# Attention and expert layer on one core: who makes the second norm of each batch

### What does this kernel compute?

```python
def reference(x, ctx, ...):
    # attention: 16 heads of 16 features, a relative bias added to the scores
    x = x + attention(_layernorm(x), ctx, ctx, Wq, bq, Wk, bk, Wv, bv, rel_emb)
    # the second norm: its output feeds router, experts and shared expert
    x = x + ffn(_layernorm(x), gate_w, Wg, Wu, Wd, Ws_g, Ws_u, Ws_d)
    return x

def _layernorm(x, axis=-1, eps=1e-05):
    m = jnp.mean(x, axis=axis, keepdims=True)
    v = jnp.var(x, axis=axis, keepdims=True)
    return (x - m) / jnp.sqrt(v + eps)
```

### What does the change do?

The instruction that makes x2 = (x1 - mean) * inverse root, one of 128x256 elements for each batch, leaves VectorE and is issued by GpSimd: behind the two subtractions of maxima and ahead of everything else of the step. Its waits stay the same: for the inverse root, for the transposes of the x2 before, and for the split of the x2 before. In the last batches, where VectorE had three such instructions between those of the shared expert, they are left out there and made by GpSimd's ordinary steps.

```diff
@@ gpsimd
+            def second_norm(b, s):
+                pool.wait_ge(rstd2, b + 1)
+                wait(pool, x2t_done, b - 1)
+                wait(pool, x2w_done, b - 1)
+                pool.tensor_scalar(x2[s % 2][:, :], x1[s % 2][:, :], mv2[s % 2][:, 0:1], rs2[s % 2][:, 0:1],
+                                  ALU.subtract, ALU.mult).then_inc(x2_done, 1)
+
             def split_words(b, s):
                 pool.wait_ge(x2_done, b + 1)
@@ gpsimd, body
                 if live(b + 1):
                     less_max(b + 1, s + 1, 3)
+                if live(b - 2):
+                    second_norm(b - 2, s - 2)
                 if s % 2 == 0:
@@ vector
-            def second_norm(b, s):
-                dve.wait_ge(rstd2, b + 1)
-                wait(dve, x2t_done, b - 1)
-                wait(dve, x2w_done, b - 1)
-                dve.tensor_scalar(x2[s % 2][:, :], x1[s % 2][:, :], mv2[s % 2][:, 0:1], rs2[s % 2][:, 0:1],
-                                  ALU.subtract, ALU.mult).then_inc(x2_done, 1)
-
@@ vector, body
                     add_bias_and_max(b + 1, s + 1, 1)
-                if live(b - 2):
-                    second_norm(b - 2, s - 2)
                 if isinstance(b, int) and b == -3:
@@ vector, last_batches
                 probs_out(b, s, 1)
-                second_norm(b - 2, s - 2)
                 normalise(b - 1, s - 1)
...
                 steps.tokens_lo(1, 1)
-                second_norm(b - 1, s - 1)
                 steps.hidden_lo(0, 0, 0)
...
                 steps.hidden_lo(0, 0, 3)
-                second_norm(b, s)
                 steps.product(1, 0)
```

### What does the profiler show before the change?

One profiled execution on the slowest core, in us unless ns is written; L12 is line 12 of the kernel. 1 busy time (PEld: TensorE's weight loads), 2 busy tenths in 40 slices (PEclk: granted clock), 3 DMA queues, 4 the chain that ended last, 5 costly groups with the idle time before them and its releaser, 6 DMA issues.

```text
span 2587.1 us, 61373 instructions
## 1 busy us (share of the span) xinstructions
PE 2542.6 (98%) x19988; PEld 2184.4 (84%) x19988; DVE 1947.5 (75%) x6955; ACT 1565.0 (60%) x3467; POOL 1521.5 (59%) x1689
## 2 busy tenths in 40 slices
PE   8999999999999999999999999999999999999997
PEld 7888888888888888888888878888888888888886
DVE  8999999999999986785555556666666666666664
ACT  7899999999999994433333334444444444444443
POOL 6888888888888860000000136666666666666764
PEclk9999999999999999999999999999999999999999
DMA  4233333333333324222322346666666666666654
GB/s 130 86 98 94 90 95 94 98 90 91 97 94 94 90 79 161 84 93 98 97 97 97 106 106 121 121 120 115 116 117 117 118 120 118 120 122 121 121 96 53
DMA packets 330500, 270.16 MB, mean 104 GB/s; under 512 B 154096, under 2 KB 300912, under 8 KB 330096
## 3 DMA queue, kind: packets, MB, share of 16 engines
q1 hardware_dynamic: 279968, 198.91, 28.0%
q0 software_dynamic: 49152, 67.14, 16.0%
q10 hardware_dynamic: 1104, 0.79, 0.1%
HBM read 130.44 MB, written 102.76 MB: 90 GB/s over the span
## 4 chain that ended last, share of the span: by engine, by line
PE 83%; DVE 10%; issue 4%; ACT 2%; DMA 1%; POOL 0%; DVEq 0%; SPq 0%; ACTq 0%; POOLq 0%
PE bank L1170 36%; PE quad L1190 12%; PE quad L473 8%; PE quad L1194 6%; PE bank L449 4%; PE quad L495 4%; PE quad L413 4%; PE quad L484 3%; PE quad L427 3%; DVE sc L796 3%; PE quad L507 2%; DVE nbias L1457 1%; PE quad L404 1%; PE quad L438 1%; ACT hhi L1286 1%
## 5 line engine op out<-in xcount | busy, mean ns | idle before, releaser
L1170 PE MATMUL bank<-xhi,whi 128*128 128x512 f32 x1536 | 600.7, 391 | 9.8 <-DVE nbias L1457 9.7
L1170 PE MATMUL bank<-xhi,wlo 128*128 128x512 f32 x1536 | 598.5, 390 | 0.0
L1170 PE MATMUL bank<-xlo,whi 128*128 128x512 f32 x1536 | 598.2, 389 | 0.0
L1126 POOL DMA_INDIRECT out<-yo,idx x256 | 418.7, 1635 | 239.7 <-DVE yo L1484 166.3
L1106 POOL DMA_INDIRECT inp<-normed_rows,idx x256 | 294.8, 1152 | 421.8 <-DVE xlo L1432 307.5
L1190 PE MATMUL quad<-wd_parts,hhi 128*128 128x512 f32 x1536 | 528.2, 398 | 0.0
L1286 ACT ACTIVATE hhi<-nbias 128x512 fp32r<-128x512 f32 x384 | 242.9, 632 | 393.4 <-DVE nbias L1457 393.3
L1464 DVE TENSOR_TENSOR hlo<-nbias,hhi 128x512 fp32r<-128x512 f32 x384 | 265.9, 692 | 270.4 <-ACT hhi L1286 270.4
L1280 ACT ACTIVATE nbias<-bank 128x512 f32<-128x512 f32 x384 | 228.8, 596 | 379.7 <-PE bank L1170 379.7
L796 DVE CUSTOM_DVE_ANT_0 sc<-bank,nbias 128x128 f32<-128x128 f32 x2048 | 451.8, 286 | 4.5 <-PE bank L449 3.4
L1194 PE MATMUL quad<-wd_parts,hlo 128*128 128x256 f32 x1536 | 369.1, 281 | 0.0
(11 more groups left out here) (114 smaller groups left out, 4150.9 us busy)
## 6 DMA issues: line engine op xcount, KB each, us to landing
xt<-in_x SPq DMA_DIRECT2D x128, 128.0 KB, 2.7
ct<-in_ctx SPq DMA_DIRECT2D x64, 256.0 KB, 3.5
x_rows<-x SPq DMA_DIRECT2D x128, 128.0 KB, 3.1
normed_rows<-x2w SPq DMA_DIRECT2D x128, 128.0 KB, 1.7
normed_rows_transposed<-x2T SPq DMA_DIRECT2D x128, 128.0 KB, 2.0
inp<-normed_rows_transposed SPq DMA_DIRECT2D x32, 512.0 KB, 5.5
res<-x_rows SPq DMA_DIRECT2D x32, 512.0 KB, 5.0
out<-yo SPq DMA_DIRECT2D x32, 512.0 KB, 3.4
```

The costliest lines, as they stand in the source:

```text
L1126: pool.indirect_dma_start(out=out_rows, in_=yo[q % 2][:, r, :], in_offset=None, out_offset=bass.IndirectOffsetOnAxis(ap=idx_e[es][:, q * R ...
L1170: last = pe.matmul(bank[:, :], w[k][ws][:, c * F + f * P:c * F + (f + 1) * P], x[s][:, c, :], start=m == 0, stop=m == len(parts) - 1)
```

### What were the times without the change?

| | |
|---|---|
| median of 3 runs | 2586.72 us (2585.0 to 2589.19) |
| the profiled execution's own time | 2588.89 us |
| its span in the profile | 2587.1 us |
| mean granted TensorE clock | 0.996 of full |
| busy over the span: TensorE, VectorE, ScalarE, GpSimd | 98%, 75%, 60%, 59% |

### Did it help?

The edit cost 1.5% of the run time.

| | before | after |
|---|---|---|
| median of 4 runs | 2587.34 us (2585.0 to 2589.19) | 2625.04 us (2622.02 to 2632.06) |
| ratio | | 1.0148, 95% interval 1.0136 to 1.016 |
| span of the profiled execution | 2587.1 us | 2620.2 us |
| start of the experts' first gather in the span | 1458.0 us | 1482.1 us |
| from there to the end | 1129.1 us | 1138.1 us |

The change makes the kernel 1.5% slower.

A forecast was written before the change was run, and what follows sets the result against it. TensorE's chain of waits was taken to bound the attention phase, with VectorE following. VectorE's relief counted as nothing; a late norm on GpSimd, about 0.15 us a pair over 64 pairs, added 10 us: 2596 us, range 2564 to 2618.

The forecast's parts named there:

- the size of the norm on GpSimd: Attention phase, GpSimd: estimated 0.5 to 0.7 us a batch, from the 128x256 addition at 0.74 us with one tensor read less.
- The work fits in total: Attention phase, GpSimd: some 1.15 us a batch idle, mostly waiting for VectorE's statistics (0.87 us), has room for the norm.
- 0.1 to 0.3 us late in every second batch, 10 us in all: Norm behind the long context subtraction ends 408.4 to 408.6, TensorE transposes from 408.32; about 0.15 us a pair, 64 pairs.
- Statistics come sooner and give part of it back: Attention phase: the lighter VectorE delivers statistics some 0.2 us earlier, which recovers part of the norm's lateness.
- VectorE follows TensorE, so its relief is worth little: Attention phase: the chain of waits runs through TensorE alone, so removing VectorE's 0.82 us norm is worth little by itself.
- the gaps between TensorE's groups: Attention phase: closing them gives at most about 0.15 us a batch, 20 us in all; if VectorE sets the pace, 2567 us.

### Why was the prediction wrong?

The measured outcome: the time rose from 2587.3 to 2625.0 us. The prediction said slower, 2596 us, at most 2618 us. Its direction and the kind of wait that it named were right; one term was mis-sized, two readings built on that term fell with it, and what the change gives and costs elsewhere was counted as nothing.

**Main cause.** The norm takes 1.23 us on GpSimd, and x2 stands at the end of a stretch of GpSimd's work without a gap, so that TensorE waits for x2 in every second batch (64 times, 28.2 us over the whole kernel; before the change once, 1.1 us). With the norm cut to its subtraction (the multiplication left out), 0.615 us in the same place and order, two such waits were left (1.8 us) and the kernel took 2579.1 us: the further 0.61 us of the instruction makes 46 us, the whole loss and more. With the full 1.23 us but placed ahead of the two subtractions, so that x2 comes about 2 us sooner, it took 2598.0 us and TensorE's matmuls waited for x2 not once.

In the attention phase alone, by the start of the experts' first gather: VectorE's relief with the short norm gives 13.7 us, the long norm ahead of the subtractions takes 12.9 us of that back (1444.3 to 1457.2), and its place behind them costs 25.0 us more. Together that is the 24.1 us lost.

**The step that failed: the size of the norm on GpSimd.** It was estimated at 0.5 to 0.7 us, from an addition of two 128x256 tensors at 0.74 us, "with one tensor read less". The norm reads one tensor less and takes 1.7 times as long. It does two operations with a scalar for each partition; the single subtraction with a broadcast mean took 0.615 us. Whether the second operation or the form of the scalars makes the difference wasn't isolated. Put at 1.23 us, the prediction's own reading (a norm begun at 407.90, wanted at 408.32, 0.2 us of it won by sooner statistics) gives 0.6 to 0.8 us of delay in every second batch, by estimate 39 to 52 us over 64 pairs in place of 10, which is above its range. Of the Trainium skill, the page "GPSIMD Engine Reference", section "Engine selection", says that elementwise work with two inputs is about twice as slow on GpSimd as on VectorE and that with one input it runs roughly at line rate. The trace doesn't bear out the second part for this form: 1.23 us against the 0.41 us of VectorE's first norm of the same form and shape before.

**"The work fits in total."** GpSimd had 1.15 us a batch idle, and 1.23 us do not fit. The idle time was besides not one free stretch but two waits, for VectorE's statistics and for its attention output (before, 300 to 800 us: total, times, longest):

```profile
POOL rs L307 <- DVE mv L739: 55.7, 68, 1.2
POOL x L351 <- DVE att L810: 15.4, 68, 0.3
```

With the same 1.23 us of work added on GpSimd for nobody, and VectorE's norm kept, the kernel took 2598.8 us: the first gather of the experts came 8.1 us later. So the load alone, without anybody waiting for its result, costs about a third of the 24 us lost in the attention phase.

**"0.1 to 0.3 us late in every second batch, 10 us in all."** The pattern was right: TensorE waits in every second batch. The size was 0.44 us (28.2 / 64). Ordering the norm ahead of the subtractions gave back 25 us of the attention phase, and TensorE's visible waits for x2 amount to 28.2 us; the two roughly agree, so the waits were the right thing to count, at their real size. The rows of the kernel after read as a round that sets this size: TensorE's stall delays the next scores, these delay VectorE's maxima and statistics, and GpSimd, which has almost no slack any more, idles for both (6.7 and 4.7 us of 500). The prediction took GpSimd's start as given.

**"Statistics come sooner and give part of it back."** They did come sooner, 3.5 us behind TensorE's transposes of the outputs in place of 3.7 us, but not soon enough. With VectorE's statistics put one place ahead and nothing else changed the kernel took 2616.6 us, 8.4 us less. Lightening GpSimd elsewhere gained nothing: with the addition of the value bias taken off it (0.74 us a batch) the kernel took 2633.0 or 2624.3 us, depending on where VectorE made it, and the attention phase was 19.4 or 10.9 us longer than with the change alone. The time was freed ahead of a wait for the maxima (1.2 us idle), and VectorE, which feeds that wait, had more to do. With 0.92 us of roots moved from the late step into the other one it took 2640.6 us, as the other one then was late. GpSimd's work between each of the two waits and x2 is what counts.

**"VectorE follows TensorE, so its relief is worth little."** The forecast counted nothing for it. Measured with the short norm it was 10.5 us (2579.1 against 2589.6 us), and 13.7 us in the attention phase alone: within the 20 us that the gaps between TensorE's groups had allowed, but no smaller than the 10 us of delay that made up the forecast. So VectorE did hold TensorE back a little, and this error went the other way than that of the norm.

**What the prediction left out: the expert phase.** 9.0 of the 33.1 us between the two spans lie behind the first gather, where the change touches no instruction. VectorE's own waits there that nothing in the profile ends, before (first two lines) and after:

```profile
DVE nbias L1457 <- issue: 10.1, 5, 2.1
PE bank L1170 <- DVE nbias L1457: 8.3, 6, 4.4
```

```profile
DVE nbias L1454 <- issue: 14.9, 8, 2.3
PE bank L1167 <- DVE nbias L1454: 14.4, 6, 3.7
```

Eight stalls of VectorE, of about 2 us, in place of five, and 6.1 us more that TensorE waits for it. The other 3.1 us are TensorE's own work: it was busy 1110.1 us there after, 1107.1 us before. The granted clock shows where they arise. After, it was at 0.50 (1.2 of 2.4 GHz) in three stretches behind the first gather (1558.8 to 1562.0, 1811.5 to 1814.2, 2217.4 to 2220.3 us), before in one (1535.9 to 1538.8). Just ahead of each TensorE had waited for VectorE: 3.73, 3.11 and 2.27 us after, 4.37 us before. The second one after:

```profile
1811.53 0.80 PE L1167 MATMUL bank<-xhi,whi 128*128 128x512 f32 x1 [3.11 <-DVE nbias L1454]
1812.12 0.63 PE L1167 MATMUL bank<-xlo,whi 128*128 128x512 f32 x1
...
1816.05 0.39 PE L1167 MATMUL bank<-xlo,whi 128*128 128x512 f32 x1
```

The part behind the first gather took 1129.0 to 1130.6 us in the four kernels whose VectorE makes as many instructions a step as before, and 1132.9 to 1145.8 us in the six where it makes one fewer. That is one profiled execution of each (that of the longest, the norm ahead of the subtractions, was 6.9 us above its kernel's median), and it shows a connection with VectorE's program, not its mechanism. Of the Trainium skill, the page "Runtime: NRT & Kernel Launch", section "Instruction fetch mechanics", says that instructions are fetched in blocks of 256 and that a taken branch to a block not at hand stalls the engine; this would fit, and no run here isolates it. The kernel with the short norm, with VectorE's shorter program, had five stalls and 1132.9 us, so the number of instructions alone doesn't settle it.

**Open.** How the 25 us divide between the round over the statistics and that over the maxima: the first alone gave back 8 to 11 us, the second was not shortened by itself. A run meant to take TensorE's wait away by transposing x2 later took 2717.7 us because of a new 0.9 us wait for ScalarE in every step, and says nothing on it.

### What carries over to other kernels?

Before moving an instruction to another engine, find a row of that very form there (operation, operands that are scalars for a partition, shape); a neighbour with more inputs is no bound, and here a factor of two in one instruction turned 10 us of gain into 38 us of loss. If an engine's idle time is about as long as what it is to take on, count it as full, and look at which waits the idle time consists of: time saved ahead of a wait brought nothing here, and time added between a wait and a result that TensorE needs made it wait. Lay the result that another engine waits for ahead of the engine's long independent work, as the norm placed ahead of the two subtractions shows (2598 against 2625 us), though the move itself still gained nothing over the kernel before (2589.6 us).

### What did the hardware show?

- GpSimd makes a two-operation instruction with two scalars for each partition on 128x256 fp32 in 1229 ns, an addition of two tensors of that shape in 738 ns, and a subtraction of a broadcast column in 615 ns.
- VectorE took 818 ns for the second norm before, on average, and 413 ns for the first norm of the same form and shape. The second one stood where GpSimd was subtracting maxima. The first norm too took 548 ns on average in the kernel with GpSimd's norm ahead of the subtractions, and 0.45 to 0.72 us in the four instances from 404 to 426 us, where GpSimd's addition or cast of a whole tile ran beside it. That GpSimd is the reason wasn't tested by itself.
- The expert phase took 1129 to 1146 us with the same instructions in it, and VectorE's stalls there that nothing in the profile ends rose from 5 to up to 10.
- Behind waits of TensorE of 2.27 to 4.37 us in the expert phase the granted clock was 0.50 for about 3 us (1811.5 to 1814.2 us, for one), and a matmul of 128x512 took 0.63 us in place of 0.39.
